# A graph kernel: edge stages in another order, three banks for aggregation, and node tiles spread through the layers' gathers

**Trace summary.** One profiled execution on the slowest core, in us unless ns is written; L12 is line 12 of the kernel. 1 busy time (PEld: TensorE's weight loads), 2 busy tenths in 40 slices (PEclk: granted clock), 3 DMA queues, 4 the chain that ended last, 5 costly groups with the idle time before them and its releaser, 6 DMA issues. The chain is left out here.

```text
span 3220.8 us, 52169 instructions
## 1 busy us (share of the span) xinstructions
PE 2380.3 (74%) x14280; PEld 1854.4 (58%) x14280; DVE 1996.4 (62%) x9884; ACT 1677.3 (52%) x3948; POOL 1326.3 (41%) x1381
## 2 busy tenths in 40 slices
PE   5777777777988888886767787667887676677752
PEld 4656666665666666665545555455555555466642
DVE  6555555555777777776645576555656665677753
ACT  3555555555756666665523365233465444366752
POOL 2333433333054455431355513555413454334555
PEclk7888999898988999998878899788899887788876
DMA  7454544444444444432346564456653333354441
GB/s 106 124 133 127 144 130 140 136 136 126 145 131 128 132 135 136 126 107 91 117 130 180 166 175 121 118 151 174 173 146 112 109 119 101 92 157 134 150 131 61
DMA packets 563583, 422.63 MB, mean 131 GB/s; under 512 B 82484, under 2 KB 490464, under 8 KB 563295
## 3 DMA queue, kind: packets, MB, share of 16 engines
q1 hardware_dynamic: 518959, 330.25, 35.6%
q0 software_dynamic: 43904, 88.44, 10.5%
q10 hardware_dynamic: 432, 0.60, 0.1%
HBM read 225.91 MB, written 194.74 MB: 131 GB/s over the span
## 5 line engine op out<-in xcount | busy, mean ns | idle before, releaser
L980 POOL DMA_INDIRECT er<-u,slot_rows x588 | 562.6, 957 | 792.4 <-DMA hs_d<-er 395.2
L974 POOL DMA_INDIRECT found_rows<-table_d,chunk_i x196 | 194.7, 993 | 521.0 <-DVE chunk_i L1540 475.9
L456 ACT ACTIVATE ob<-zb,fbias,ri 128x128 f32<-128x128 f32 x784 | 320.7, 482 | 2.3 <-DMA out_rows<-ob 2.3
L980 POOL DMA_INDIRECT er<-in_x,dst_all x196 | 186.1, 950 | 276.2 <-issue 258.5
L1757 DVE CUSTOM_DVE_ANT_0 junk<-bank,er 128x129 f32<-128x129 f32 x588 | 135.8, 286 | 250.1 <-issue 169.9
L727 DVE SCALAR_TENSOR_TENSOR g1T<-bseg,g1T,bank 128x128 f32<-128x128 uint8 x567 | 196.4, 346 | 151.9 <-remote 83.3
L1027 POOL DMA_INDIRECT out_rows<-hT,logit_c x196 | 194.5, 993 | 227.3 <-issue 217.4
L397 PE MATMUL bank<-x1T,ws_s 128*128 128x512 f32 x392 | 222.0, 650 | 84.9 <-ACT xT L422 73.7
L414 PE MATMUL bank<-h1T,ws_s 128*128 128x512 f32 x392 | 242.6, 705 | 51.9 <-DVE ri L529 26.0
L385 PE MATMUL bank<-w2a_s,xT 128*128 128x128 f32 x1568 | 248.3, 297 | 38.0 <-issue 37.0
L372 PEld LDWEIGHTS bank<-ws_s,h2T 128*128 128x128 f32 x1568 | 242.8, 221 | 12.7
(11 more groups left out here) (251 smaller groups left out, 5857.6 us busy)
## 6 DMA issues: line engine op xcount, KB each, us to landing
xr<-in_x SPq DMA_DIRECT2D x196, 256.0 KB
u<-e SPq DMA_DIRECT2D x196, 256.0 KB
out_rows<-ob SPq DMA_DIRECT2D x196, 256.0 KB
hs_d<-er SPq DMA_DIRECT2D x147, 256.0 KB
u<-r SPq DMA_DIRECT2D x98, 256.0 KB
hr<-hs_d SPq DMA_DIRECT2D x98, 256.0 KB
bseg<-seg_d SPq DMA_DIRECT2D x147, 128.0 KB
msg_d<-mrow SPq DMA_DIRECT2D x49, 256.0 KB
```

What stands on the lines that cost most here:

```text
L456: op = nc.scalar.activation(ob[:, k, j, :], zb[:, u % 4, j, :], ACT.Identity, scale=ri[:, u % 4, 0, j:j + 1], bias=fbias[:, u % 4, j:j + 1])
L974: gp.indirect_dma_start(found_rows[:, k, j, :], None, table_d, bass.IndirectOffsetOnAxis(chunk_i[:, c], 0)).then_inc(rank_in[k], 16)
L980: gp.indirect_dma_start(er[:, t % 4, j, 0:D], None, rows, bass.IndirectOffsetOnAxis(ids[:, t * J + j:t * J + j + 1], 0)).then_inc(done[t % ...
```

**Starting point.**

| | before |
|---|---|
| median of 3 runs | 3223.1 us (3206.92 to 3237.12) |
| profiled execution | 3222.63 us |
| its span | 3220.8 us |
| mean granted TensorE clock | 0.864 |
| TensorE busy | 2380.3 us (74%) |
| VectorE busy | 1996.4 us (62%) |
| ScalarE busy | 1677.3 us (52%) |
| GpSimd busy | 1326.3 us (41%) |

**Computes.**

```python
m = concat([x[src], edge_attr], 1)
h_N = segment_sum(relu(m @ W1.T + b1), dst, N)
x = layernorm(x + relu(concat([x, h_N], 1) @ W2.T))
# three layers over the same edges; after the first two a relu
q, k, v = h @ Wq + bq, h @ Wk + bk, h @ Wv + bv
logits = sum(q[dst] * k[src], -1) / sqrt(128)
alpha = segment_softmax(logits, dst)
h = segment_sum(alpha[:, None] * v[src], dst, N) + h @ Ws + bs
...
out = layernorm(x + h)
```

**Modification.** In the source stage the steps' order is new on TensorE, ScalarE and VectorE: edge work goes first, and the node tile lies between the second use of bank 3 and that of bank 4. In the destination stage two groups of transposes move into the middle of the node tile. Sixteen steps of the source stage and twelve of the destination stage carry no node tile any more. The first two layers carry 27 each: 16 at the head and 11 spread over the later steps. Their aggregation uses banks 5 (sums), 6 (new rows) and 7 (rows turned back), one buffer each, where it had two and three in turn, some of them node banks; the softmax uses bank 2, which the node tiles use too, in place of bank 7. On VectorE the softmax steps that read this bank come ahead of the logits. The third layer still carries 36 and the output stage two more than before.

```diff
 def src_nodes(i):
 
-    return 1
+    return 0 if 0 <= i < NT and i % 3 == 2 else 1
 
 
 def dst_nodes(i):
 
-    return 1
+    return 0 if 0 <= i < NT and i % 4 == 3 else 1
...
+        return [i for i in range(FIRST, NT) if i < 12 or i % 7 in (3, 6)]
...
-            for part in (h3, y) if y_bank == 1 else (y, h3):
-                part()
+            h3()
+            y()
+            if between is not None:
+                between()
...
+        def soft_reads(l, i):
+
+            read = [(GROUP_FIRST[g + 1] - 1 + phase, soft_count(l, g, step, 6))
+                    for g in range(NG) for phase, step in ((3, 1), (5, 3), (8, 5), (9, 6))]
+            done = [n for at, n in read if at <= i]
+            return max(done) if done else None
...
-                node_pe(pe, *node)
+                if on(3):
+                    t, k = i - 3, (u - 3) % 2
+                    pe.wait_ge(s_v[0], (i - 2) * 5 + 2)
+                    if on(4):
+                        pe.wait_ge(s_a[2], count(0, t - 1))
+                    for j in range(J):
+                        mm = nc.tensor.transpose(bank[6][:, j * P:(j + 1) * P], e1[:, k, j, :], ident[:, :])
+                    mm.then_inc(s_e[3], 1)
+                if on(4):
+                    t, k = i - 4, u % 2
+                    pe.wait_ge(s_a[2], count(0, t))
+                    if on(5):
+                        pe.wait_ge(s_a[3], count(0, t - 1))
+                    nc.tensor.matmul(bank[7][:, :], ws_s[:, 0, :], e1T[:, k, :], start=True, stop=True).then_inc(s_e[4], 1)
                 if on(1):
                     t, k = i - 1, (u - 1) % 2
                     pe.wait_ge(s_a[0], count(0, t))
...
                         mm = nc.tensor.matmul(bank[4][:, c], seT[:, k, c], w1a_s[:, :], start=False, stop=j == J - 1)
                     mm.then_inc(s_e[1], 1)
                     if on(2):
-                        pe.wait_ge(s_v[0], (i - 2) * 5 + 1)
+                        pe.wait_ge(s_v[0], (i - 2) * 5 + 3)
                     for j in range(J):
                         c = slice(j * P, (j + 1) * P)
                         mm = nc.tensor.matmul(bank[5][:, c], seT[:, k, c], w2a_s[:, :], start=True, stop=True)
                     mm.then_inc(s_e[2], 1)
-                if on(3):
-                    t, k = i - 3, (u - 3) % 2
-                    pe.wait_ge(s_v[0], (i - 2) * 5 + 4)
-                    if on(4):
-                        pe.wait_ge(s_a[2], count(0, t - 1))
-                    for j in range(J):
-                        mm = nc.tensor.transpose(bank[6][:, j * P:(j + 1) * P], e1[:, k, j, :], ident[:, :])
-                    mm.then_inc(s_e[3], 1)
...
-                    pe.wait_ge(s_a[1], count(0, min(i - 1, NT - 1) if isinstance(i, int) else i - 1))
+                node_pe(pe, *node)
+                if on(5):
+                    t, k = i - 5, (u - 5) % 2
+                    pe.wait_ge(s_a[3], count(0, t))
+                    pe.wait_ge(s_a[1], count(0, min(i - 1, NT - 1)))
...
+                if node_runs(*node):
+                    node_pe(pe, *node, between=transposes)
+                else:
+                    transposes()
...
+                    if any(group_of(i, phase) is not None for phase in (3, 5, 8, 9)):
+                        held = max([k for k in nodes_at if k < i], default=None)
+                        if held is not None:
+                            pe.wait_ge(act_x1T, count(0, min(nodes_at[held] - 3, DENSE_TILES - 1)))
                     g = group_of(i, 3)
                     if g is not None:
                         c, n = chunks_of(g)
                         pe.wait_ge(a_v, count(b0, GROUP_FIRST[g + 1] - 1))
                         if l or g:
                             pe.wait_ge(soft_dve, soft_count(l, g, 0, 6))
-                        nc.tensor.transpose(bank[7][0:n, 0:P], logit_c[:, c:c + n], ident[:, :]).then_inc(soft_pe, 1)
+                        nc.tensor.transpose(bank[2][0:n, 0:P], logit_c[:, c:c + n], ident[:, :]).then_inc(soft_pe, 1)
...
                     if fused and on(LAG + 1):
                         t = i - LAG - 1
                         pe.wait_ge(b_v[1], count(b0 * 4, t, 4))
-                        nc.tensor.matmul(row_bank(t)[:, :], wv_s[:, l, :], g1T[:, t % 2, :], start=False, stop=True).then_inc(b_e[1], 1)
+                        nc.tensor.matmul(bank[6][:, :], wv_s[:, l, :], g1T[:, t % 2, :], start=False, stop=True).then_inc(b_e[1], 1)
                     if fused and on(LAG):
                         t = i - LAG
                         pe.wait_ge(b_scaled, count(b0, t))
                         pe.wait_ge(b_v[0], count(b0, t))
-                        if t >= 2:
-                            pe.wait_ge(b_v[1], count(b0 * 4, t - 2, 4))
-                        elif t == 1:
-                            pe.wait_ge(act_h2T, count(0, nodes_done(l) - 5))
+                        if b0 + t:
+                            pe.wait_ge(b_v[1], count(b0 * 4, t - 1, 4))
                         for j in range(J):
-                            mm = nc.tensor.matmul(agg_bank(t)[:, j * P:(j + 1) * P], hr[:, t % 3, j, :], sel[:, t % 2, j, :],
+                            mm = nc.tensor.matmul(bank[5][:, j * P:(j + 1) * P], hr[:, t % 3, j, :], sel[:, t % 2, j, :],
                                                   start=True, stop=True)
                         mm.then_inc(b_e[0], 1)
                     if fused and on(LAG + 2):
                         t = i - LAG - 2
                         pe.wait_ge(relu_ready, count(b0, t))
+                        if b0 + t:
+                            pe.wait_ge(b_rows, b0 + t)
                         for j in range(J):
-                            mm = nc.tensor.transpose(row_bank(t)[:, j * P:(j + 1) * P], hT[:, t * T + j * P:t * T + (j + 1) * P],
+                            mm = nc.tensor.transpose(bank[7][:, j * P:(j + 1) * P], hT[:, t * T + j * P:t * T + (j + 1) * P],
                                                      ident[:, :])
                         mm.then_inc(b_e[2], 1)
                     if fused and on(LAG):
                         t = i - LAG
-                        if t >= 3:
-                            pe.wait_ge(b_rows, count(b0, t - 3))
-                        elif t == 0 and l:
-                            pe.wait_ge(b_rows, b0)
-                        elif t == 1:
-                            pe.wait_ge(act_h1T, count(0, nodes_done(l) - 4))
-                        elif t == 2:
-                            pe.wait_ge(act_x1T, count(0, nodes_done(l) - 3))
-                        nc.tensor.matmul(row_bank(t)[:, :], ws_s[:, l, :], hT[:, t * T:(t + 1) * T], start=True, stop=False)
-                    if l and i == FIRST:
-                        pe.wait_ge(b_rows, b0 - 1)
-                    node_pe(pe, *node)
+                        if b0 + t:
+                            pe.wait_ge(relu_ready, b0 + t)
+                        nc.tensor.matmul(bank[6][:, :], ws_s[:, l, :], hT[:, t * T:(t + 1) * T], start=True, stop=False)
+                    node_pe(pe, *node, z_free=soft_reads(l, i))
...
                     nc.scalar.activation(seT[:, u % 2, :], bank[3][:, :], ACT.Copy).then_inc(s_a[0], 1)
-                node_x(act, *node)
-                node_act(act, *node)
                 if on(2):
                     act.wait_ge(s_v[0], (i - 1) * 5)
                     root(emv[:, u % 2, :, 1], ers[:, :], edge_root)
-                if on(1):
-                    t, k = i - 1, (u - 1) % 2
-                    act.wait_ge(s_e[1], count(0, t))
-                    if on(3):
-                        act.wait_ge(S_out[0][k], slot_count(0, t - 2, k, 2))
-                    nc.scalar.activation(mrow[:, k], chunk_rows(bank[4][:, :]), ACT.Relu).then_inc(s_a[1], 1)
                 if on(3):
                     t, k = i - 3, (u - 3) % 2
                     act.wait_ge(s_e[3], count(0, t))
...
                     if on(6):
                         act.wait_ge(s_e[6], count(0, t - 2))
                     nc.scalar.activation(g1T[:, k, :], bank[7][:, :], ACT.Relu, bias=bscol_s[:, 0:1]).then_inc(s_a[3], 1)
+                if on(1):
+                    t, k = i - 1, (u - 1) % 2
+                    act.wait_ge(s_e[1], count(0, t))
+                    if on(3):
+                        act.wait_ge(S_out[0][k], slot_count(0, t - 2, k, 2))
+                    nc.scalar.activation(mrow[:, k], chunk_rows(bank[4][:, :]), ACT.Relu).then_inc(s_a[1], 1)
                 if on(5):
                     t, k = i - 5, (u - 5) % 2
                     act.wait_ge(s_e[5], count(0, t))
                     if on(7):
                         act.wait_ge(S_out[2][k], slot_count(0, t - 2, k, 2))
                     nc.scalar.activation(r1[:, k], chunk_rows(bank[3][:, :]), ACT.Copy).then_inc(s_a[4], 1)
+                node_x(act, *node)
+                node_act(act, *node)
...
-                node_zy(dve, *node)
-                if on(1):
```

(128 more changed lines are left out.)

72 lines of the change are left out of this document (11 added, 61 removed).

**Estimate beforehand.** It took TensorE in the first edge stage as near its limit, with waits for bank 3 as the gap. From 3223 us, less 65, 110 and 70, plus 135, it got about 3113; predicted 3115 us, range 3030 to 3190.

**Outcome.** Slower: a run takes 0.63% more time than it did.

The changed kernel takes 3231.32 us (median of 37 runs, 3207.71 to 3259.17); beside it the kernel before took 3211.82 us (37 runs). The ratio is 1.0063, with a 95% interval of 1.0045 to 1.0081: slightly slower, where 3115 us (3030 to 3190) was forecast. The profiled execution has a span of 3230.8 us against 3220.8 us.

What follows compares the result with a forecast made beforehand.

Steps and rivals of the forecast that it cites:

- sixteen iterations of the source stage lose their tile and give 7 us each, 110 us: First edge stage: an edge tile alone estimated at 8 us of the 15.0 us step, so sixteen iterations save 110 us.
- a tile's 6.8: Time per node tile at the first layer's head, 11 tiles in 75 us, including part of the layer's own work.
- The new order takes about 2 us from each step that keeps its tile, 65 us: First edge stage: most of the 2.7 us wait for bank 3 goes, in some 33 iterations, saving 65 us.
- Destination stage, 60 us for the tiles and 10 for the order: Second edge stage: twelve tiles leave at 5 us each, saving 60 us; its order gives perhaps 10 us.
- Layers, 5 us a tile, 130 us: First two layers: 26 returning tiles cost 5 us each, adding 130 us, since TensorE is already busy there.
- the strongest way to the other side: Layers: bank waits make 26 tiles cost 8 us each, 208 us; edge stages give 120; total 3311 us; slower: chance 0.07.

**Why the prediction was wrong.**

- **Main cause.** 3115 us was forecast and 3231.32 measured, because the source stage fell by 47.7 us and not by 175. Its step isn't set by the work that the change takes out of it. GpSimd issues six indirect DMAs per edge tile, one after another 0.30 us apart, in runs of 7.2 us or more, and a semaphore that TensorE raises while a run lasts mostly comes late, by 1.7 us in the mean before and 2.8 us after, at most 11.6 us; the work that waits for it starts so much later. With 16 of its node tiles gone and nothing else changed there, the stage took 706.5 us, against 702.5 before. The tiles moved to the first two layers made these 55.1 and 56.7 us longer, and that kernel was 3.8% slower. With the new order as well the loss shrinks: the changed kernel was 0.66% slower beside it, and 0.63% over all its runs.
- **That it is GpSimd's gathers** was shown by taking them away and putting them back. With the source rows loaded plainly by SyncE, the stage fell to 539.5 us in the kernel before, TensorE busy 92% of the time, and to 400.6 us in the changed one, TensorE busy all the time. With plain loads and the same gathers issued into a tile that nobody reads, it was back at 633.3 us. These are one execution each; the differences are 163 to 254 us.
- **The step that failed: sixteen iterations of the source stage lose their tile and give 7 us each, 110 us.** It took 15.0 us for the step, subtracted a tile's 6.8 and called the rest the edge tile's price. That holds only where work sets the step. Without GpSimd's gathers a tile taken out did give 4.7 us, two thirds of the 7. With them it gave none by itself: with the tiles moved and the order as before, a step without one took 12.5 us and the step after it 17.7, against 15.0.
- **The new order takes about 2 us from each step that keeps its tile, 65 us:** too high, for the same reason. The wait of 2.7 us for bank 3 went away, but in the same 300 us VectorE came to wait 74.7 us for ScalarE, and ScalarE 36.6 us for something that the profile calls "remote"; in the longest case, 8.7 us, it was a signal of TensorE, raised at 413.13 us by a matmul whose recorded end is 401.5 us. With the tiles where they were, the order and the banks together gave 0.77%, some 22 us; on the same chip the destination stage alone was 26.7 us shorter, so no gain in the source stage is shown. With the tiles moved, the order did give 51 us there (706.5 to 655.5 us). The wait for bank 3 was where late hand-overs showed: of the transposes whose result ScalarE empties from that bank, 39 of 43 had their signal late in the trace before. VectorE waited twice as long in the same stretch, for "remote":

```profile
DVE ey L1612 <- remote: 116.4, 19, 7.5
```

- **Destination stage, 60 us for the tiles and 10 for the order:** right in size, -60.3 us, but by luck. The tiles alone gave 20.2 us there, a third of what was forecast for them; the other 40 came with the order, four times what it was given.
- **Layers, 5 us a tile, 130 us:** right in kind, a little high; 26 tiles cost 96.5 us, 3.7 us each. The single banks and the softmax in the node bank cost nothing that shows: with 14 tiles each the two layers took 444.9 and 436.3 us with them and, on the same chip, 442.7 and 443.2 us without. So of the strongest way to the other side one half, a tile at 8 us because the engines wait for one another over the banks, didn't happen; the other half, edge stages that give 120 us in all, did (108.0).
- **Open.** The third layer carries the same number of tiles and took 14.4 us more, 5.2 us more in a second profile of the changed kernel. No run isolates this; the other stages of these two profiles differ by up to 15 us as well. The granted clock of the source stage fell with the waits, from 0.91 to 0.83 in the mean, and a matmul took 0.168 us of busy time in the mean after, against 0.158 before (221.83 us for 1322, 230.89 us for 1466). By an estimate from these, TensorE's work there would have taken some 30 us less at the old rate; no run separates that from the late signals. What inside the chip makes the signals late isn't shown either, only when they are, nor whether the issuing or the transfers that it starts do it. That the matmuls themselves end later than the profile models them isn't excluded, though groups that take 0.6 to 1 us each had their signals less than 0.1 us apart.

**What to carry to other kernels.**

Before subtracting an engine's work from a step, see whether the step is made of work: an engine 77% busy beside many waits put down to "remote" or to a neighbour that had long finished may stand in a stage of late hand-overs, and less work in it need not shorten it. Look at what GpSimd issues in those gaps; two indirect DMAs in place of six made this whole kernel 139 us faster, with other rows loaded than the right ones, and a third of the stage's node tiles taken out, with nothing else changed there, made the stage no shorter. Shorter runs of them, or fewer hand-overs between engines while they are issued, are untested. A short run that replaces the suspected DMAs by plain ones, and one that keeps them with nobody waiting, tell it in two executions.

**What the runs showed of the hardware that was not expected.**

- In the source stage before, 183 of 293 signals that TensorE raised during GpSimd's runs came over 0.3 us late, by 1.7 us in the mean of all; outside the runs 24 of 207, by 0.12 us. After, it is 144 of 207, by 2.8 us. The gap of 0.30 us between two indirect DMAs of a run mostly doesn't let them through. A signal raised early in a run comes at once: in the trace before none of 111 in the first 3.5 us was late, and 182 of 191 after that; in the trace after none of 47 in the first 1.5 us, and 54 of 72 from there to 3.5 us. With runs of two indirect DMAs alone, 2.2 us, none of 80 was late in the kernel before, and 27 of 90 in the changed one, by 0.24 us in the mean of all.
- Of VectorE's 61 and ScalarE's 142 signals in the source stage's runs before none was late, but VectorE's come early in the runs. In the destination stage before (800 to 1400 us) 111 of VectorE's 274 were late, 109 of them among the 114 raised 4.5 us or more into a run; of ScalarE's 151 none was.
- The Trainium skill, Trainium Architecture — The Big Picture, section "What this means for kernel authors", says that the engines are independent processors, and that a matmul on TensorE doesn't block a copy on VectorE unless a semaphore stands between them. The traces add a case to this: the semaphore itself comes late while a third engine, GpSimd, issues indirect DMAs, by up to 11.6 us in the source stage after.
- The matmul that ends at 401.5 us in the profile has its semaphore's rise at 413.13 us. The Trainium skill, Perfetto Trace Analysis, section "Summary: the profiler window per engine type", says that a TensorE instruction's end is an estimate and that the semaphore's way is hidden from its window. This trace agrees: the 11.6 us are in no row of TensorE, only in the waiting engine's gap.
- Taking the gathers away also raised the granted clock of the source stage, from 0.92 in the kernel before and 0.83 in the changed one (windows of 300 us) to 1.00 of 2.4 GHz in both; TensorE was then busy 92% and 100% of the time, against 77% and 74%.
